# MoE rows turned by crossbar transfers, small sums in front of the roots on GpSimd, slot numbers written once as integers

## The chip, the cores and the metric

The kernel runs on one core of a Trainium2 chip. The metric is device microseconds of one execution of the whole program. The kernel before took 2274.1 us (median of 3 runs, 2268.11 to 2277.15).

## The reference

Tokens `x` (64 sequences of 128) go through an embedding with positions, two transformer layers (causal attention over one head of width 256, feed-forward of width 1024, layer norms), a gated slot attention block with four heads, and a mixture of experts: 8 experts, the 2 best per token, and a shared expert of twice the width.

```python
h = emb[x] + pos
for l in range(2):
    q, k, v = h @ wq[l], h @ wk[l], h @ wv[l]
    attn = softmax(where(causal, q @ k.T / 16, -inf))
    h = layer_norm(h + (attn @ v) @ wo[l])
    h = layer_norm(h + relu(h @ wup[l] + bup[l]) @ wdown[l] + bdown[l])
h = h + gated_slot_attention(rms_norm(layer_norm(h)))   # swish q, k, v; log-sigmoid gate; scans; softmax; swish; rms_norm; w_o
x = layer_norm(h)
scores = softmax(x @ router_w)                           # 8 experts
top_scores, top_idx = top_k(scores, 2)
routed = sum(s_e * ((silu(x @ gate_w[e]) * (x @ up_w[e])) @ down_w[e]) for the two e of top_idx)
shared = (silu(x @ shared_gate_w) * (x @ shared_up_w)) @ shared_down_w
out = h + shared + routed
```

What matters here is that every token's normalised row `x` is needed three times: by the router, by the shared expert, and, scattered by expert, by the routed experts.

## The kernel before

**Numbers.** Products that need more than 16 bits are made from pairs: a float32 operand is written as a high float16 half and a low float16 half (the operand minus the high half), weights are scaled by 64, and a product is three float16 matmuls (high by high, high by low, low by high; `passes`). Some small products, the router's among them, are float32 matmuls.

**First stage.** 8192 tokens are 32 groups of two sequences (256 tokens). A group passes through some 130 steps in five instruction streams (TensorE "P", ScalarE "A", VectorE "D", GpSimd "G", and transfers issued by SyncE "S"). Each step is a row of a table with an estimated length, what it waits for, and what must be done with a buffer before the step of a later group may write it (`layer_rows`, `slot_rows`, `early_rows`). A small list scheduler, `schedule`, runs when the program is built: it turns the table into one fixed order for each engine and gives every product its PSUM bank. So many groups are in flight at once, and a changed length, or a step that goes, moves the order on all engines.

The steps that matter here, for a group g:

- `res./D`: the result of the slot attention is added to the residual in `HO`; `keep_h/S` stores it to HBM, and behind it on the same queue a transfer of zeros clears 2 MB of the table `xs_by_expert` for the next group.
- `fstat/D`, `froot/G`, `fnorm/D`: statistics, inverse root and application of the norm that makes `XN`, float32, 256 tokens by 256 features.
- `mx/P`: four float32 TensorE transposes of `XN` into a PSUM bank (`turn`, L1212). `mx/A`: two copies of the bank, a float32 one to `XF` (L1558) and the high half to `XP` (L1428). `mx/D`: the low half (L1865). `keep_x/S` stores the pair.
- `router/P`: four float32 matmuls with `XF` as the stationary operand and `rw` (8 columns) as the moving one. The trace has two records for each float32 matmul, so eight. Then `router/D`, `choice/D`, `rank/P` (two float16 matmuls with 16 columns, L1374 and L1375), `rank/D`, which makes the slot numbers `rank4` and casts them twice, to `cur4` and to `SIDX`, and `scat/G`, four indirect transfers of `XN` to `xs_by_expert`.
- Every norm (`mstat`, `ostat`, `nstat`, `fstat`; seven a group, with the two layers) ends on VectorE with a small addition of eps to the variance (`stats`, L1700), and GpSimd takes the power of minus one half (`inverse_root`, L1606). The norm inside the slot attention has the same addition as a VectorE step of its own, `root/D` (L1845).

In the last groups' time, when fewer steps are left, the shared expert's products for the first ten groups fill in (`eg`, `eu`, `ed`; `eload/S` and `estore/S` move their rows).

**Later stages.** `tables` turns the counts into tile lists; then 71 tiles of 256 rows are gathered and go through their experts, then the rest of the shared expert, then the results are combined. None of this is touched by the change. TensorE's stream enters it when its first-stage stream is done.

## Time and profile before

| | us |
|---|---|
| median of 3 runs | 2274.1 |
| the profiled execution | 2277.13 |
| span of its trace | 2275.4 |
| first stage on TensorE: first and last start | 65.08 to 1761.02 |
| TensorE busy | 2154.2 (95%) |
| VectorE busy | 1737.2 (76%) |
| ScalarE busy | 1487.4 (65%) |
| GpSimd busy | 1239.1 (54%) |
| granted TensorE clock, mean | 0.979 |

The busy shares are averages over stages with different limits. The chain that ended last is TensorE for 81% of the span. Matmuls overlap, so the length of one record isn't what it costs; the distance from the start of one group of records to the start of the next is.

### The profile page before, as it was taken

The page shows a single profiled execution, that of the slowest core. Times are in us where ns is not written, and L with a number is a line of the kernel's source. Part 1 is how long each engine was busy: PE and PEld are TensorE (multiplying, and loading weights), DVE is VectorE, ACT ScalarE, POOL GpSimd, SP SyncE. Part 2 cuts the span into 40 slices and gives each one's busy share as a digit, 9 for nine tenths or more (in the row PEclk, how much of TensorE's full clock was granted, in tenths as well). Part 3 has the DMA queues.
Part 4 walks back from the last instruction along what each step waited for, and adds up shares of the span by engine and source line. Part 5 has one row for each costly group of instructions (what it writes and reads, how often), then busy time and mean ns, then how long its engine had stood idle before and what let it go on. Part 6 is the DMA issues. An engine that isn't in the chain of part 4 may idle for free.

```text
span 2275.4 us, 52285 instructions
## 1 busy us (share of the span) xinstructions
PE 2154.2 (95%) x18981; PEld 1897.5 (83%) x18981; DVE 1737.2 (76%) x4217; ACT 1487.4 (65%) x3347; POOL 1239.1 (54%) x1349
## 2 busy tenths in 40 slices
PE   3399999999999999999999999999897999999998
PEld 2289888888888888888888888888776888898887
DVE  3466788888888888888888888878887665665777
ACT  3467777777777777777677777676642455554555
POOL 0166555655555655555655555545322666664776
PEclk7599999999999999999999999999999999999999
DMA  5900011222111222111221111223343665744676
GB/s 181 306 15 11 6 53 62 71 73 97 61 66 61 75 84 80 66 62 65 72 103 61 66 62 69 75 86 124 110 158 135 204 182 165 252 126 117 209 223 189
DMA packets 135869, 243.73 MB, mean 107 GB/s; under 512 B 22848, under 2 KB 63744, under 8 KB 135616
## 3 DMA queue, kind: packets, MB, share of 16 engines
q1 hardware_dynamic: 98736, 157.87, 19.8%
q0 software_dynamic: 32400, 81.06, 12.1%
q8 instruction: 155, 2.54, 0.4%
q10 hardware_dynamic: 4480, 1.46, 0.3%
q14 instruction: 98, 0.80, 0.1%
HBM read 137.55 MB, written 138.15 MB: 121 GB/s over the span
## 4 chain that ended last, share of the span: by engine, by line
PE 81%; DVE 7%; DMA 4%; ACT 2%; issue 2%; POOL 1%; SPq 0%; DVEq 0%; ACTq 0%; POOLq 0%
PE bank L1184 36%; PE bank L1274 14%; PE bank L891 7%; PE bank L1212 5%; PE bank L1343 5%; PE bank L941 4%; PE bank L1320 3%; PE bank L1253 2%; DMA arena<-xs_by_expert,ridx 2%; PE bank L1300 1%; PE bank L900 1%; PE bank L1395 1%; ACT arena L975 1%; DVE arena L1023 1%; PE bank L1246 1%
## 5 line engine op out<-in xcount | busy, mean ns | idle before, releaser
L1492 ACT ACTIVATE arena<-bank,bupc 128x256 f32<-128x256 f32 (+1 forms) x1024 | 394.3, 503 | 129.4 <-PE bank L1184 127.7
L1274 PE MATMUL bank<-Wdn,arena 128*128 128x256 f16 x3072 | 372.4, 273 | 0.3 <-DVE arena L1750 0.3
L1184 PE MATMUL bank<-arena,Wup 128*128 128x256 f16 x3072 | 362.2, 273 | 2.0 <-DVE arena L1712 1.5
L1274 PEld LDWEIGHTS bank<-Wdn,arena 128*128 128x128 f16 x3072 | 296.4, 98 | 42.2 <-DVE arena L1750 0.5
L1184 PEld LDWEIGHTS bank<-arena,Wup 128*128 128x128 f16 x3072 | 300.5, 98 | 36.9 <-DVE arena L1712 1.7
L891 PE MATMUL bank<-arena 128*128 128x256 f16 x2760 | 321.6, 273 | 5.1 <-DMA arena<-x_pairs 4.1
L891 PEld LDWEIGHTS bank<-arena 128*128 128x128 f16 x2760 | 270.2, 98 | 38.2 <-DMA arena<-x_pairs 5.8
L1428 ACT ACTIVATE arena<-bank 128x512 f32<-128x512 f32 (+2 forms) x352 | 191.3, 563 | 146.7 <-PE bank L1184 136.3
L1750 DVE TENSOR_TENSOR arena<-arena 128x512 f16<-128x512 f32 x256 | 198.4, 787 | 71.3 <-ACT arena L1492 70.3
L1612 POOL TENSOR_TENSOR arena<-arena,gb 128x512 f32<-128x512 f32 x128 | 163.8, 1279 | 127.5 <-ACT arena L1435 124.8
L1606 POOL TENSOR_TENSOR rstd_m<-vare_m,minus_half 128x2 f32<-128x2 f32 x64 | 66.0, 1030 | 240.8 <-DVE vare_m L1700 240.3
L1660 POOL DMA_INDIRECT xs_by_expert<-arena,cur x128 | 129.3, 1010 | 106.7 <-issue 59.9
L975 ACT ACTIVATE arena<-arena 128x512 f16<-128x512 f32 x115 | 72.4, 630 | 170.8 <-DVE arena L1023 170.3
L1212 PE MATMUL bank<-ident,arena 128*128 128x128 f32 x1152 | 161.4, 275 | 21.1 <-DVE arena L1718 18.1
L1616 POOL TENSOR_TENSOR arena<-arena,gb 128x512 f32<-128x512 f32 x128 | 172.3, 1346 | 9.1
L941 PE MATMUL bank<-arena 128*128 128x256 f16 x1380 | 170.7, 274 | 5.8 <-DVE arena L1028 5.6
L856 POOL DMA_INDIRECT arena<-xs_by_expert,ridx x142 | 135.1, 952 | 71.8 <-issue 42.7
L882 POOL DMA_INDIRECT arena<-y_by_slot,yidx x128 | 133.7, 1044 | 61.7 <-issue 39.1
L1640 POOL TENSOR_TENSOR arena<-arena,bdn 128x512 f32<-128x512 f32 x64 | 83.3, 1301 | 154.0 <-DVE arena L1756 153.7
L1212 PEld LDWEIGHTS bank<-ident,arena 128*128 128x128 f32 x1152 | 133.0, 142 | 26.5 <-DVE arena L1718 19.6
L941 PEld LDWEIGHTS bank<-arena 128*128 128x128 f16 x1380 | 135.1, 98 | 23.2 <-DVE arena L1028 7.2
L1028 DVE TENSOR_TENSOR arena<-arena 128x512 f16<-128x512 f32 x115 | 79.6, 692 | 85.1 <-ACT arena L975 85.1
(219 smaller groups left out, 4735.2 us busy)
## 6 DMA issues: line engine op xcount, KB each, us to landing
xs_by_expert<-zero SPq DMA_DIRECT2D x32, 2048.0 KB, 8.0
y_by_slot<-arena SPq DMA_DIRECT2D x71, 256.0 KB, 2.1
h_rows<-arena SPq DMA_DIRECT2D x32, 256.0 KB, 2.1
x_pairs<-arena SPq DMA_DIRECT2D x32, 256.0 KB, 2.0
arena<-x_pairs SPq DMA_DIRECT2D x32, 256.0 KB, 4.6
arena<-h_rows SPq DMA_DIRECT2D x32, 256.0 KB, 4.7
out<-arena SPq DMA_DIRECT2D x32, 256.0 KB, 2.8
expert_weights<-arena SPq DMA_DIRECT2D x10, 768.0 KB, 5.5
```

The lines of the kernel that those rows point to most:

```text
L856: pool.indirect_dma_start(XR[i % NXR][:, j], None, xs, bass.IndirectOffsetOnAxis(ridx[:, i, j:j + 1], 0)).then_inc(xr_ready[i % NXR], 16)
L882: pool.indirect_dma_start(YG[n % NYG][:, j, c], None, yt, bass.IndirectOffsetOnAxis(yidx[:, k:k + 1], 0)).then_inc(yg_ready[n % NYG], 16)
L891: i = pe.matmul(dst, lhs, rhs, start=(n == 0), stop=(n == len(pairs) - 1))
L941: i = pe.matmul(bank[6 + use % 2][:, j * D:(j + 1) * D], h[:, c, k, j * P:(j + 1) * P], w[:, 2, a, k], start=opens and q == 0, stop=shuts ...
L1184: i = pe.matmul(dst, lhs, rhs, start=(n == 0), stop=(n == len(pairs) - 1))
L1212: i = pe.transpose(ps(g, name)[:, k * GT + j * P:k * GT + (j + 1) * P], src[:, j, k * P:(k + 1) * P], ident[:])
L1274: i = pe.matmul(ps(g, n)[:, j * D:(j + 1) * D], xa[:, k, j * P:(j + 1) * P], wa[:, k], start=q + j + k + p == 0, stop=q == 3 and j == G - ...
L1428: act.activation(dst, ps(g, name)[:] if src is None else src, ACT.Copy, **kw).then_inc(free[BANK[name, g]], 1)
L1492: i = act.activation(dst[:, m], ps(g, n)[:, m * GT:(m + 1) * GT], ACT.Relu, scale=IWS, bias=bupc[:, l, 2 * q + m:2 * q + m + 1])
L1612: pool.tensor_tensor(dst, dst, gb[:, l, n:n + 1].to_broadcast([P, G, D]), ALU.mult).then_inc(pool_step, 1)
L1616: pool.tensor_tensor(dst, dst, gb[:, l, n:n + 1].to_broadcast([P, G, D]), ALU.add).then_inc(sem, 1)
L1750: dve.tensor_tensor(flat(AP[l][(4 * g + q) % NAP][:, 1]), flat(RT[l][q % 2]), flat(AP[l][(4 * g + q) % NAP][:, 0]), ALU.subtract).then_inc ...
```

## The change

The turning of `XN` leaves TensorE. ScalarE (`mh/A`) and VectorE (`ml/D`) make the two float16 halves of `XN` as they lie, token by token, in a new buffer `XNP`. Then SyncE issues two transposing transfers (`mt/S`), each from 128 partitions of 512 float16 numbers, that write `XP`, the turned pair. `XF` is gone; the router takes the pair `XP` and a pair `rwp` made of `rw`, in twelve float16 matmuls. `keep_x/S` waits for the transfers. The additions of eps become GpSimd instructions on two numbers a partition, in front of the power; `root/D` is gone. The slot numbers are cast once, into `SIDX`, and the scatter reads its offsets there. Semaphores of the set-up and of the expert weights are joined, which changes no order. `zsum` gets a wait for the release of the group before.

```diff
-    row("mstat/D", 1.5, ["z/D"], ["m1/A"])
-    row("mroot/G", 1.4, ["mstat/D"])
+    row("mstat/D", 1.2, ["z/D"], ["m1/A"])
+    row("mroot/G", 1.8, ["mstat/D"])
...
-    row("root/D", .2, ["ssq/A"], ["root/G"])
-    row("root/G", .85, ["root/D"], ["res./D"])
+    row("root/G", 1.25, ["ssq/A"], ["res./D"])
...
-    row("fnorm/D", .85, ["froot/G"], ["mx/P", "scat/G"])
-    row("mx/P", .45, ["fnorm/D"])
-    row("mx/A", 1.25, ["mx/P"], ["router/P", "keep_x/S"])
-    row("mx/D", .74, ["mx/A"])
-    row("keep_x/S", 2.5, ["mx/D"])
-    row("router/P", .95, ["mx/A"])
+    row("fnorm/D", .85, ["froot/G"], ["ml/D", "scat/G"])
+    row("mh/A", .62, ["fnorm/D"], ["mt/S"])
+    row("ml/D", 1.1, ["mh/A"])
+    row("mt/S", 3.0, ["ml/D"], ["router/P", "keep_x/S"])
+    row("keep_x/S", 2.5, ["mt/S"])
+    row("router/P", .7, ["mt/S"])
...
+                dve.tensor_scalar(rwp[:, 0], rw[:], WS, None, ALU.mult)
...
+                dve.scalar_tensor_tensor(rwp[:, 1], rw[:], WS, rwp[:, 0], ALU.mult, ALU.subtract)
...
+                def turn_x(g):
+                    if g:
+                        sp.wait_ge(*filled(g - 1, "rl"))
+                        sp.wait_ge(xp_stored, 16 * g)
+                    sp.wait_ge(xn_ready, 2 * g + 2)
+                    for j in range(G):
+                        sp.dma_start(XP[:, :, :, j * P:(j + 1) * P].rearrange("p a k t -> p (a k) t"),
+                                     XNP[:, j].rearrange("p a d -> p (a d)"), transpose=True).then_inc(xm_ready, 16)
...
-                        pe.wait_ge(*taken(g, "mx"))
+                    if stem == "router":
+                        pe.wait_ge(xm_ready, 16 * G * (g + 1))
                         vacant(g, "rl")
                         for j in range(G):
-                            i = products(ps(g, "rl")[:, j * NE:(j + 1) * NE],
-                                         [(XF[:, k, j * P:(j + 1) * P], rw[:, k]) for k in range(KB)])
+                            i = by_token(ps(g, "rl")[:, j * NE:(j + 1) * NE], both(rwp), both(XP), j)
...
-                        act.activation(flat(XF), ps(g, n)[:], ACT.Copy)
-                        take(g, n, flat(XP[:, 0]))
+                        act.wait_ge(xn_ready, 2 * g + 1)
+                        act.activation(XNP[:, :, 0], XN, ACT.Copy).then_inc(mh_made, 1)
...
                 def inverse_root(g, at):
-                    pool.wait_ge(var_ready[at], g + 1)
+                    c = (3 if at[0] in "mo" else 2) * g
+                    var = ssq[:] if at == "r" else NORM[at][1][:, :, 1]
+                    if at == "r":
+                        pool.wait_ge(sq_ready, g + 1)
+                    else:
+                        pool.wait_ge(var_ready[at], g + 1)
+                    pool.tensor_tensor(NORM[at][2][:], var, floor_of["o" if at == "f" else at[0]][:], ALU.add).then_inc(rstd_ready[at], 1)
+                    pool.wait_ge(rstd_ready[at], c + 1)
                     pool.tensor_tensor(NORM[at][3][:], NORM[at][2][:], minus_half[:], ALU.pow).then_inc(rstd_ready[at], 1)
...
-                    link(i)
-                    dve.tensor_scalar(vare[:], mv[:, :, 1], eps, None, ALU.add).then_inc(var_ready[at], 1)
+                    i.then_inc(var_ready[at], 1)
...
-                    if stem == "mx":
-                        dve.wait_ge(*taken(g, n))
-                        dve.tensor_tensor(flat(XP[:, 1]), flat(XF), flat(XP[:, 0]), ALU.subtract).then_inc(xm_ready, 1)
+                    if stem == "ml":
+                        dve.wait_ge(mh_made, g + 1)
+                        dve.tensor_tensor(XNP[:, :, 1], XN, XNP[:, :, 0], ALU.subtract).then_inc(xn_ready, 1)
...
-                        dve.tensor_copy(cur4[:], rank4[:]).then_inc(slot_ready, 1)
-                        dve.tensor_copy(SIDX[:, G * 2 * g:G * 2 * (g + 1)], rank4[:])
+                        dve.tensor_copy(SIDX[:, G * 2 * g:G * 2 * (g + 1)], rank4[:]).then_inc(slot_ready, 1)
```

**TensorE's order, a group in the middle of the first stage.** Before, from the transposes of `XN` (the row with L1212) to the router's matmuls (`rw`); L1246 is the turning of attention weights of another group, L1343 and L1300 belong to slot attention of other groups:

```order
L1246 MATMUL bank7<-ident,arena 128x128 x2
L1212 MATMUL bank5<-ident,arena 128x128 x4
L1184 MATMUL bank2<-arena,Wup 128x256 x12
L1184 MATMUL bank6<-arena,Wup 128x256 x12
L1253 MATMUL bank1<-arena 128x256 x2
L1184 MATMUL bank4<-arena,Wqk 128x256 x12
L1184 MATMUL bank0<-arena,Wqk 128x256 x12
L1184 MATMUL bank3<-Wvo,arena 128x256 x12
L1343 MATMUL bank7<-arena 128x64 x8
L1300 MATMUL bank5<-arena,tri 128x256 x2
L1184 MATMUL bank1<-rw,arena 128x8 x4
```

Now, at the same place, where L1266 is the same turning of attention weights, L1204 the pair products, L1273 the attention's values:

```order
L1266 MATMUL bank2<-ident,arena 128x128 x2
L1204 MATMUL bank1<-arena,Wup 128x256 x12
L1204 MATMUL bank0<-arena,Wup 128x256 x12
L1204 MATMUL bank3<-Wvo,arena 128x256 x12
L1273 MATMUL bank5<-arena 128x256 x2
```

and the router's matmuls (`rwp`) further on:

```order
L1204 MATMUL bank1<-arena,Wup 128x256 x12
L1204 MATMUL bank7<-arena,Wup 128x256 x12
L1204 MATMUL bank5<-rwp,arena 128x8 x12
L1294 MATMUL bank6<-Wdn,arena 128x256 x12
L1232 MATMUL bank0<-ident,arena 128x128 x4
```

The four transposes are gone, and the router has moved behind two more quarters of the feed-forward, to where the rank's two matmuls stood before.

**SyncE's order, a group.** Before, the store of `HO`, the clearing for the next group, the store of the pair:

```order
L1131 DMA h_rows<-arena 128x512
L1138 DMA xs_by_expert<-zero 128x8x512
L1135 DMA x_pairs<-arena 128x1024
```

Now the two transposing transfers stand between the clearing and the store:

```order
L1138 DMA h_rows<-arena 128x512
L1154 DMA xs_by_expert<-zero 128x8x512
L1146 DMA_TRANSPOSE arena<-arena 128x4x128 x2
L1151 DMA x_pairs<-arena 128x1024
```

**GpSimd's order, two roots in a row.** Before:

```order
L1606 TENSOR_TENSOR rstd_f<-vare_f,minus_half 128x2
L1606 TENSOR_TENSOR rstd_o1<-vare_o1,minus_half 128x2
L1629 TENSOR_SCALAR shift_o1<-mv_o1,rstd_o1 128x1 x2
L1640 TENSOR_TENSOR arena<-arena,bdn 128x512
```

Now each power has its addition ahead of it:

```order
L1625 TENSOR_TENSOR vare_f<-mv_f,floor_o 128x2
L1627 TENSOR_TENSOR rstd_f<-vare_f,minus_half 128x2
L1625 TENSOR_TENSOR vare_o1<-mv_o1,floor_o 128x2
L1627 TENSOR_TENSOR rstd_o1<-vare_o1,minus_half 128x2
L1650 TENSOR_SCALAR shift_o1<-mv_o1,rstd_o1 128x1 x2
L1661 TENSOR_TENSOR arena<-arena,bdn 128x512 x2
```

## Rows read from the trace of the kernel before

**Rows 1.** Busy time by stretch: length; then busy us (instructions) of each engine; clock.
```profile
core 0: us, PE busy (x) PEld busy (x) DVE busy (x) ACT busy (x) POOL busy (x), PEclk, DMA share, GB/s
60.00:100.00 40.00, 11.47 (x46) 7.89 (x46) 19.96 (x38) 17.61 (x33) 3.49 (x4) 0.54 0.94 320
1000.00:1100.00 100.00, 100.00 (x893) 88.69 (x891) 83.60 (x230) 74.19 (x174) 57.17 (x64) 1.00 0.21 72
1560.00:1620.00 60.00, 58.31 (x532) 51.46 (x532) 51.37 (x144) 42.29 (x95) 25.82 (x27) 1.00 0.25 91
1620.00:1680.00 60.00, 53.37 (x426) 44.35 (x425) 48.44 (x138) 32.17 (x62) 16.71 (x19) 0.91 0.34 121
1680.00:1740.00 60.00, 51.70 (x469) 45.27 (x468) 52.50 (x142) 16.98 (x33) 16.30 (x17) 0.99 0.45 158
1740.00:1766.00 26.00, 19.77 (x161) 15.77 (x159) 13.50 (x23) 6.88 (x12) 3.82 (x5) 0.96 0.40 133
```

**Rows 2.** TensorE in time, one group's period: start us, us, line, tiles, count.
```profile
1017.97 0.95 PE L1184 MATMUL bank<-rw,arena 128*128 128x8 f32 x8
1018.78 0.41 PE L1246 MATMUL bank<-ident,arena 128*128 128x128 f32 x2
...
1022.62 1.16 PE L1320 MATMUL bank<-arena 64*128 64x128 f32 x16
1023.71 1.49 PE L1274 MATMUL bank<-Wdn,arena 128*128 128x256 f16 x12
1025.03 2.78 PE L1184 MATMUL bank<-arena,Wup 128*128 128x256 f16 x24
1027.65 0.17 PE L1374 MATMUL bank<-member,strict 128*128 128x16 f16 x1
1027.68 0.17 PE L1375 MATMUL bank<-member,ones 128*128 128x16 f16 x1
1027.70 1.47 PE L1274 MATMUL bank<-Wdn,arena 128*128 128x256 f16 x12
...
1034.24 0.60 PE L1212 MATMUL bank<-ident,arena 128*128 128x128 f32 x4
1034.67 2.78 PE L1274 MATMUL bank<-Wdn,arena 128*128 128x256 f16 x24
```

**Rows 3.** SyncE's transfers in time, middle of the stage.
```profile
1011.69 0.32 SPq L1135 DMA_DIRECT2D x_pairs<-arena  x1
1041.67 0.32 SPq L1131 DMA_DIRECT2D h_rows<-arena  x1
1042.04 0.43 SPq L1138 DMA_DIRECT2D xs_by_expert<-zero  x1
1060.00 0.32 SPq L1135 DMA_DIRECT2D x_pairs<-arena  x1
```

**Rows 4.** Transfers by kind: count, KB each, us from issue to landing.
```profile
xs_by_expert<-zero SPq DMA_DIRECT2D x32, 2048.0 KB, 8.0
x_pairs<-arena SPq DMA_DIRECT2D x32, 256.0 KB, 2.0
arena<-x_pairs SPq DMA_DIRECT2D x32, 256.0 KB, 4.6
rw<-in_L_ffn_router_w ACTq DMA_DIRECT2D x1, 8.0 KB, 14.3
```

**Rows 5.** VectorE and GpSimd in time, one norm and its root.
```profile
1013.92 0.25 DVE L1698 BATCH_NORM_AGGREGATE mv_m<-stat_m 128x2 f32<-128x6 f32 x2
1014.20 0.17 DVE L1700 TENSOR_SCALAR vare_m<-mv_m 128x2 f32<-128x2 f32 x1
1014.28 1.29 DVE L1750 TENSOR_TENSOR arena<-arena 128x512 f16<-128x512 f32 x2
...
1014.45 1.06 POOL L1606 TENSOR_TENSOR rstd_m<-vare_m,minus_half 128x2 f32<-128x2 f32 x1 [2.23 <-DVE vare_m L1700]
1015.61 0.50 POOL L1629 TENSOR_SCALAR shift_m<-mv_m,rstd_m 128x1 f32<-128x1 f32 x2
```

**Rows 6.** Last groups: stores of the pair and the router's matmuls.
```profile
1662.12 0.32 SPq L1135 DMA_DIRECT2D x_pairs<-arena  x1
1689.24 0.32 SPq L1135 DMA_DIRECT2D x_pairs<-arena  x1
...
1665.44 0.96 PE L1184 MATMUL bank<-rw,arena 128*128 128x8 f32 x8
1689.46 1.06 PE L1184 MATMUL bank<-rw,arena 128*128 128x8 f32 x8
1712.92 0.96 PE L1184 MATMUL bank<-rw,arena 128*128 128x8 f32 x8
```

**Rows 7.** The end of the first stage: GpSimd's first gather, TensorE's first turn of stage two.
```profile
1732.15 1.01 POOL L856 DMA_INDIRECT arena<-xs_by_expert,ridx  x1 [7.49 <-DVE widx L1110]
...
1764.60 1.09 PE L900 MATMUL bank<-ident,arena 128*128 128x128 f32 x8 [0.78 <-DVE arena L1924]
```

More of the change, by code:

```diff
@@ L79, in layer_rows @@
     row("dn/D", .72, ["dn3/P", "hr/G"], ["o1/A"])
-    row("ostat/D", 1.5, ["dn/D"], ["o1/A"])
-    row("oroot/G", 1.4, ["ostat/D"])
+    row("ostat/D", 1.2, ["dn/D"], ["o1/A"])
+    row("oroot/G", 1.8, ["ostat/D"])
     row("o1/A", .85, ["oroot/G"], ["x.1/P", "z.1/D"] if l == 0 else [("res./D", NHS)])
@@ L92, in row @@
         rows.append((at, us, list(after), [(x, 1) if isinstance(x, str) else x for x in gone]))
-    row("nstat/D", 1.5, ["o3.1/G"], ["norm/D"])
-    row("nroot/G", .85, ["nstat/D"], ["norm/D"])
+    row("nstat/D", 1.2, ["o3.1/G"], ["norm/D"])
+    row("nroot/G", 1.25, ["nstat/D"], ["norm/D"])
     row("norm/D", .85, ["nroot/G"], ["gx/P"])
@@ L134, in slot_rows @@
     row("osw/D", .72, ["otanh/A"])
-    row("ssq/A", 1.3, ["osw/D"], ["root/D"])
+    row("ssq/A", 1.3, ["osw/D"], ["root/G"])
     row("ot/P", .45, ["osw/D"])
@@ L155, in slot_rows @@
     row("rank/P", .3, ["choice/D"])
-    row("rank/D", 1.35, ["rank/P"], ["scat/G"])
+    row("rank/D", 1.8, ["rank/P"], ["scat/G"])
     row("scat/G", 6.0, ["rank/D", "fnorm/D"])
@@ L190 @@
 SHUTS |= {f"{n}/D": n for n in ("gx", "q", "k", "fv0", "fv1", "A0", "A1", "gz", "B0", "B1", "o", "ot")}
-SHUTS |= {"decay/D": "D", "st/A": "st", "gp/A": "gp", "res./D": "w", "mx/A": "mx", "router/D": "rl", "rank/D": "rk"}
+SHUTS |= {"decay/D": "D", "st/A": "st", "gp/A": "gp", "res./D": "w", "router/D": "rl", "rank/D": "rk"}
 SHUTS |= {"el0/D": "eg0", "em0/D": "eu0", "el1/D": "eg1", "em1/D": "eu1", "ey/D": "ey"}
@@ L331, in build @@
         minus_half = sb("minus_half", [P, G])
+        floor_of = {at: sb(f"floor_{at}", [P, G]) for at in "monr"}
         zmax = sb("zmax", [P, G * HEADS])
@@ L427, in build @@
         BT = cut(2).rearrange("p (a c t) -> p a c t", a=2, c=4)
-        PPT, XF = (feat(cut()) for _ in range(2))
+        PPT = feat(cut())
+        XNP = cut().bitcast(F16).rearrange("p (j a d) -> p j a d", j=G, a=2)
         O, TO, HO, XN = (tok(cut()) for _ in range(4))
@@ L528, in build @@
         yg_scaled = sem("y_weighed")
-        var_ready = {at: sem(f"variance_ready_{at}") for at in NORM}
+        var_ready = {at: sem(f"variance_ready_{at}") for at in NORM if at != "r"}
         rstd_ready = {at: sem(f"rstd_ready_{at}") for at in NORM}
@@ L584, in att_dst @@
             return Wao[:, a, k]
+        NSET = 4 * NL + 5
         steps = [0]
@@ L1407, in do @@
                         early(g, n, stem, q)
-                    elif stem in ("mx", "router", "rank"):
+                    elif stem in ("router", "rank"):
                         moe(g, n, stem)
@@ L1546, in slot @@
                     elif stem == "ssq":
-                        after(var_ready["r"], g)
+                        after(rstd_ready["r"], 2 * g)
                         act.wait_ge(os_ready, g + 1)
@@ L1553, in moe @@
                 def moe(g, n, stem):
[L1554 to L1559 removed]
+                    if stem == "mh":
+                        after(xm_ready, 16 * G * g)
+                        act.wait_ge(xn_ready, 2 * g + 1)
+                        act.activation(XNP[:, :, 0], XN, ACT.Copy).then_inc(mh_made, 1)
                     elif stem == "rexp":
@@ L1857, in slot @@
                     elif stem == "fnorm":
-                        past(g - 1, "mx")
+                        after(xn_ready, 2 * g)
                         after(xs_stored, 16 * G * 2 * g)
```

85 lines of the change are left out of this document (41 added, 44 removed).

## The prediction

> **What bounds the kernel now.** I read the busy times by stretch first. In the middle of the first stage TensorE is busy for the whole 100 us at full clock, VectorE 84, ScalarE 74, GpSimd 57 [rows 1]. The reader is to see that nothing but TensorE's own work sets the pace there: the group period is 48.3 us (1011.69 to 1060.00, [rows 3]), and no idle time of TensorE is inside it. The two ends differ. From 60 to 100 us TensorE works 11.5 of 40 us, at about half clock; the first group runs alone and each latency shows. From 1560 to 1766 us TensorE is idle 22.9 us (1.7, 6.6, 8.3 and 6.2, [rows 1]), as the last groups thin out, and one stretch has a clock of 0.91. Then I read TensorE in time, to price its steps by the distance between starts [rows 2], then SyncE's queue and landings [rows 3, 4], then the end of the stage. There the gathers of stage two are issued at 1732.15, and TensorE turns their rows only at 1764.60, after its own first-stage stream [rows 7]. So what ends the stage is TensorE's stream, not the tables, with some 25 us to spare once the transfer has landed. Stage two isn't touched; it starts earlier or later by what the first stage gives.
>
> **TensorE's work.** Removed: four transposes, 0.43 us (1034.24 to 1034.67, a turn of the same kind, [rows 2]). The router before: 0.81 us for eight records (1017.97 to 1018.78). The router after: twelve float16 matmuls with a full load of weights and 8 columns. The trace shows no run of such, so it is bounded. Below: the rank's two, with 16 columns, start 0.03 us after one another and the next group 0.02 us later, 0.03 us each, 12 x 0.03 = 0.33 us rounded. But these are two alone, whose loads could be fetched ahead. Above: a float16 matmul with 256 columns takes 0.109 us (24 in 2.62 us, 1025.03 to 1027.65), 12 x 0.109 = 1.31 us. The nearest run of records with few columns is L1320, sixteen in 1.09 us (1022.62 to 1023.71), 0.068 us each, 12 x 0.068 = 0.82 us; those are float32 with 128 columns, so a little dear. I take 0.65 us, below that row and far above the pair. A group saves 0.43 + 0.81 - 0.65 = 0.59 us, 32 groups 18.9 us.
>
> The Trainium skill ("TensorE: Matmul & The Clock Gate", section on the wait of 56 ns) has a floor of about 25 ns between matmuls however few the columns, and about 62 ns for each when the sequencer decodes them by its own program. The rank's pair agrees with the first figure; as an estimate from that page, twelve take 0.3 us by the one and 0.74 us by the other, and the saving would be 30 or 16 us.
>
> **The transfers in the steady part.** The chain of `XN` now goes through a copy on ScalarE, a subtraction on VectorE and two transfers on SyncE, and TensorE waits for them in front of the router; behind that wait stands all of its stream. The low half is ready where the pair was stored before, about 1011.7 [rows 3], as both orders have the subtraction at the same place, and the router now stands where the rank stood, 1027.65 [rows 2]. The cover is 16 us. The price of two transposing transfers of 128 KB each isn't in the trace. Below: 2.0 us, the plain store of 256 KB. Above: 14.3 us, the router's weights, 8 KB in elements of a few bytes, where the pieces and not the bytes decide [rows 4]. I take 4.6 us, a load of 256 KB onto SBUF, the nearest in destination. Even the upper end is under the cover. The clearing ahead on the same queue lands 8.0 us after issue [rows 4] and is issued 18 us ahead of the pair (1042.04 to 1060.00, [rows 3]), so it is out of the way. The cost in the middle is nothing, hidden by 16 us of other groups' matmuls; without that cover it would be the whole landing, 32 times.
>
> **The transfers at the end.** In the last groups the cover is thin: from the store of the pair to the router it is 3.3 us and 0.2 us (1662.12 to 1665.44, 1689.24 to 1689.46, [rows 6]). Before, this stretch had 0.4 us of TensorE and two copies ahead; now one copy ahead and the landing behind. So each of the last five or six groups has its router 4 us or so later. The shared expert's products fill most of it, since TensorE's idle time there is only 22.9 us in 206, and the delays of successive groups overlap in part. I take +4 us, one such delay in full; bounds 0 and six delays of 4.6 us, 28 us. SyncE's queue at the end also has loads and stores of the early rows ahead of some of the transfers; that is inside these bounds.
>
> **The sums in front of the roots.** VectorE loses an instruction a norm, 0.08 to 0.11 us of its queue (the aggregates end at 1014.17, the next group starts at 1014.28, [rows 5]), plus the root's own and a cast: seven and two, about 0.9 us a group. ScalarE loses one of two copies. Both have idle time in the middle, so this gives nothing there. GpSimd gains seven additions: between 0.23 us (a TENSOR_SCALAR on one number, two in 0.50) and 1.06 us (the power) [rows 5]; I take 0.35 with its wait. That is 2.5 us a group on an engine busy 57 of 100, hidden while its chains have slack. Where they haven't, the first group's way in and the last group's way out, a root is later by 0.35 less 0.1: some six roots, +1.5 us; bounds -0.5 and +6. One cast less in front of the scatter is worth 0.08 us and is hidden by the 25 us of spare at the end.
>
> **Sum.** -18.9 + 4 + 1.5 = -13.4 us on the profiled execution's 2277.1, which is 2263.7. That execution stands 3.0 us above the median of the runs, so on the runs' scale 2274.1 - 13.4 = 2260.7; I say 2261.
>
> **Rivals.**
>
> A, the transfers are slow (ends slower). If a transfer is made block by block, the two with four blocks of 128 by 128 each take longer than the end's cover. For it: the 14.3 us row, where small pieces decide. Against it: nothing in the middle would show. At 10 us, 5.4 above my value, it is paid in the last groups: five more delays of 5.4 us are 27 us, so -13.4 + 27 = +13.6 us, 2288. It decides from about 7 us on, where five delays of 2.5 us eat the gain. Beyond 16 us it is paid in the middle as well, 32 us for each us over: at 18 us, 64 us and more, above 2330.
>
> The Trainium skill ("VectorE: DVE Perf Modes", section "The three transpose paths" and its rules for authors) gives 390 ns for a 128 by 128 transpose on TensorE and 1309 ns by the crossbar, and advises TensorE where PSUM will do as destination. As an estimate, eight blocks in series would take 10.5 us, which is rival A. For TensorE the trace shows less than its figure, four blocks in 0.43 us with their neighbours [rows 2].
>
> B, the short matmuls aren't short. At 0.109 us each the router takes 1.31 us, the saving is 0.43 + 0.81 - 1.31 = -0.07 us a group; the sum is 2 + 4 + 1.5, 7.7 us slower, 2282. The run of L1320 at 0.068 speaks against it. Or the saving comes and is lost in waits of the new order, VectorE being busy at 84 with little in hand: then the end's terms are left, 2274 to 2280.
>
> C, they cost what the rank's pair costs. 12 x 0.03 gives 0.33 us, 0.91 a group and 29 us, less 5.5: 2250.6.
>
> **Chances.** About 0.5%, 11.4 us, is what a measurement of this kernel can tell from no change, so the line for faster is 2262.7. The forecast (0.6 to 0.8 us a router, transfers inside the cover): 0.42, its own range 2255 to 2268, three quarters of it faster, a quarter the same. C 0.20, faster. B with lost gain 0.16, counted as the same. A 0.17, slower, and 0.05 for transfers past the middle's cover. Faster 0.20 + 0.32 = 0.52, same 0.10 + 0.16 = 0.26, slower 0.22. For 8 in 10 the range is 2246 to 2292: it holds the forecast, C, B and most of A.
>
> **What the profile of the changed kernel would show.** TensorE's busy time in a stretch of the middle still whole, the period 47.7 us instead of 48.3; the twelve router matmuls 0.65 us from start to start; the landing of the transposing transfers near 4.6 us and no wait of TensorE for them in the middle; between 1540 and the end of the stage some waits for them, and the stage's end near 1751. The additions on GpSimd at 0.2 to 0.4 us. The forecast is wrong if TensorE waits in the middle, if the landing is over 7 us, or if the router's twelve are under 0.4 or over 0.9 us. A longer idle time in the end can also bring the clock down for a few us more, as 0.91 shows there now [rows 1]; that is in the range, not in the sum.

## The result and the profile after

The changed kernel takes 2298.05 us (median of four runs, 2294.46 to 2300.03), the kernel before 2275.62 us in the same session. The ratio is 1.0102, with a 95% interval of 1.0075 to 1.013: 1% slower, 22 us. The prediction had 2261 us and called slower with 0.22; the time lies above its range of 2246 to 2292, too.

The profiled execution took 2297.98 us with a span of 2296.3 us, against a span of 2275.4 us before. The busy times by stretch answer to [rows 1] (columns: stretch, length, then busy us and instructions of PE, PEld, DVE, ACT and POOL, the clock, the DMA share, GB/s):

```profile
60.00:100.00 40.00, 11.11 (x46) 7.65 (x46) 20.64 (x39) 18.09 (x34) 3.54 (x4) 0.54 0.97 340
1000.00:1100.00 100.00, 98.14 (x893) 86.16 (x892) 79.86 (x218) 73.60 (x175) 61.75 (x78) 1.00 0.24 75
1560.00:1620.00 60.00, 50.63 (x446) 42.94 (x445) 48.19 (x129) 36.88 (x83) 31.51 (x41) 0.97 0.44 157
1680.00:1740.00 60.00, 59.16 (x577) 52.73 (x575) 52.44 (x130) 24.37 (x48) 10.78 (x16) 1.00 0.54 178
400.00:1400.00 1000.00, 973.74 (x8769) 851.92 (x8768) 781.01 (x2098) 724.38 (x1723) 619.11 (x779) 0.99 0.25 78
```

The second line is the one to stop at. The middle had a TensorE without a gap; now it has gaps, 26 us of idle time in the 1000 us from 400 to 1400. The same 1000 us of the kernel before:

```profile
400.00:1400.00 1000.00, 1000.00 (x8898) 884.91 (x8897) 841.03 (x2295) 747.45 (x1778) 576.49 (x642) 1.00 0.21 73
```

What TensorE waits for is one step away. From 400 to 1400 us it waits for VectorE's L1732 (the low half of a pair), in the rows of L1204, and VectorE's own longest wait in the same time is for a transfer (who waited, for whom; us in total, times, the longest):

```profile
PE bank L1204 <- DVE arena L1732: 26.3, 20, 2.6
DVE arena L1727 <- DMA xs_by_expert<-arena,SIDX: 83.0, 20, 5.4
```

The kernel before has neither row in these 1000 us. L1727 is `apply` on VectorE, here the last norm of a group, `fnorm`. It writes `XN`, and the scatter of the group before still reads `XN`; the guard is `after(xs_stored, 16 * G * 2 * g)`, unchanged by the diff. The guard was always there and never held. VectorE, GpSimd and SyncE in time, one group of the kernel after (start us, duration us, engine, line, operation; in brackets the idle time before it and its releaser):

```profile
1002.90 1.51 POOL L1681 DMA_INDIRECT xs_by_expert<-arena,SIDX  x1 [1.74 <-issue]
...
1007.34 1.45 POOL L1681 DMA_INDIRECT xs_by_expert<-arena,SIDX  x1 [0.30 <-issue]
1008.81 0.21 POOL L1625 TENSOR_TENSOR vare_f<-mv_f,floor_o 128x2 f32<-128x2 f32 x1
1009.09 0.72 POOL L1627 TENSOR_TENSOR rstd_f<-vare_f,minus_half 128x2 f32<-128x2 f32 x1
...
1013.49 0.73 DVE L1727 TENSOR_SCALAR arena<-arena,mv_f,rstd_f 128x256 f32<-128x256 f32 x2 [3.41 <-DMA xs_by_expert<-arena,SIDX]
...
1014.80 0.68 DVE L1732 TENSOR_TENSOR arena<-bank,arena 128x512 f16<-128x512 f32 x1
...
1004.33 0.32 SPq L1138 DMA_DIRECT2D h_rows<-arena  x1
1004.69 0.43 SPq L1154 DMA_DIRECT2D xs_by_expert<-zero  x1
1023.78 2.50 SPq L1146 DMA_TRANSPOSE arena<-arena  x2
1027.53 0.32 SPq L1151 DMA_DIRECT2D x_pairs<-arena  x1
```

The root is there at 1009.81 (1009.09 and 0.72), VectorE, which follows its planned order, stands idle, and the norm starts at 1013.49, 6.15 us after the last of the four scatters was issued (1007.34). L1732, for which TensorE waits, stands behind the norm in VectorE's order. In the kernel before the same two steps stand like this:

```profile
983.26 1.00 POOL L1660 DMA_INDIRECT xs_by_expert<-arena,cur  x1 [0.30 <-issue]
...
987.12 0.97 POOL L1660 DMA_INDIRECT xs_by_expert<-arena,cur  x1 [0.31 <-issue]
...
993.72 0.43 SPq L1138 DMA_DIRECT2D xs_by_expert<-zero  x1
...
997.11 0.74 DVE L1707 TENSOR_SCALAR arena<-arena,mv_f,rstd_f 128x256 f32<-128x256 f32 x2
```

Ten us lay between the last scatter's issue and the norm (987.12 to 997.11), and the 2 MB of zeros were issued 6.6 us behind the last scatter. After, the zeros are issued at 1004.69, between the first and the second scatter. So two things changed at once in this spot: the scatter is late in the group, since router, choice and rank in front of it moved with the router, and it is now under way together with the zeros.

The gaps cost more than their own length. Here is one of them, with the busy times around it and TensorE in time:

```profile
450.00:500.00 50.00, 47.41 (x416) 40.77 (x416) 36.62 (x100) 34.47 (x83) 28.49 (x36) 0.97 0.26 75
472.50:475.00 2.50, 2.50 (x14) 1.85 (x15) 2.46 (x11) 1.56 (x6) 1.82 (x2) 0.57 0.00 0
...
472.45 2.41 PE L1204 MATMUL bank<-arena,Wup 128*128 128x256 f16 x12 [2.59 <-DVE arena L1732]
474.65 2.26 PE L1204 MATMUL bank<-Wvo,arena 128*128 128x256 f16 x12
```

Behind the gap of 2.59 us the granted clock was 0.57, and twelve products took 2.20 us from start to start (472.45 to 474.65), where twelve of the same shape take 1.31 in [rows 2] (24 in 2.62). From 400 to 1400 us three stretches of 50 us stand at 0.97 and the others at 1.00. An estimate from these rows: the 24 products behind the gap took 4.30 us (472.45 to 476.75, where the next group starts) instead of 2.62, so three such falls cost 5 us, on top of the 26 us of idle time.

The router and its transfers, which the prediction was mostly about, did well (TensorE in time):

```profile
1036.75 2.79 PE L1204 MATMUL bank<-arena,Wup 128*128 128x256 f16 x24
1039.38 0.45 PE L1204 MATMUL bank<-rwp,arena 128*128 128x8 f16 x12
1039.68 1.47 PE L1294 MATMUL bank<-Wdn,arena 128*128 128x256 f16 x12
```

And the transposing transfers, by their line: count, ns shortest, median and longest; below, from issue to landing of one.

```profile
L1146 SPq DMA_TRANSPOSE arena<-arena x64: 1201/1261/2298, 333.7 to 1749.6; - x64
...
DMA to landing us min/median/max: 2.4/2.5/4.2
```

The twelve products take 0.30 us from start to start. Each transfer lands 2.5 us after its issue. The two are issued one behind the other, so the pair is there 3.75 us after the first issue (1023.78, where the store that waits for both starts at 1027.53). No row has TensorE waiting for them in the middle; only SyncE does, 26.1 us in 20 times from 400 to 1400 us, in front of its own store of the pair.

### The profile page after: what moved, and what is told of

It reads as the page before. It is cut to its first block, busy times and chain, and to the rows that moved or that the text cites. A ratio compares the mean times of both kernels' runs of the same rounds, so it can differ in the third digit from the quotient of the medians.

```text
span 2296.3 us, 52258 instructions
## 1 busy us (share of the span) xinstructions
PE 2135.3 (93%) x18981; PEld 1867.3 (81%) x18981; DVE 1666.2 (73%) x3963; ACT 1472.9 (64%) x3315; POOL 1303.7 (57%) x1577
## 3 DMA queue, kind: packets, MB, share of 16 engines
q0 software_dynamic: 32400, 81.06, 12.4%
## 4 chain that ended last, share of the span: by engine, by line
PE 60%; DVE 12%; DMA 10%; issue 7%; POOL 6%; ACT 2%; DVEq 0%; SPq 0%; ACTq 0%; POOLq 0%
PE bank L1204 26%; PE bank L898 7%; PE bank L1294 7%; DMA xs_by_expert<-arena,SIDX 7%; PE bank L1363 5%; PE bank L948 4%; POOL xs_by_expert L1681 4%; PE bank L1340 3%; PE bank L1273 2%; PE bank L1232 2%; POOL arena L889 2%; DVE arena L1841 1%; DMA arena<-xs_by_expert,ridx 1%; DVE arena L1732 1%; PE bank L1320 1%
## 5 line engine op out<-in xcount | busy, mean ns | idle before, releaser
L1204 PE MATMUL bank<-arena,Wup 128*128 128x256 f16 x3072 | 368.4, 275 | 40.3 <-DVE arena L1732 31.6
L1204 PEld LDWEIGHTS bank<-arena,Wup 128*128 128x128 f16 x3072 | 298.1, 99 | 89.2 <-DVE arena L1732 37.4
L1444 ACT ACTIVATE arena<-bank 128x512 f32<-128x512 f32 (+2 forms) x320 | 173.5, 552 | 136.6 <-PE bank L1204 96.5
L1770 DVE TENSOR_TENSOR arena<-arena 128x512 f16<-128x512 f32 x256 | 199.6, 781 | 39.8 <-ACT arena L1508 39.6
L1681 POOL DMA_INDIRECT xs_by_expert<-arena,SIDX x128 | 150.6, 1177 | 128.7 <-issue 93.6
L1232 PE MATMUL bank<-ident,arena 128*128 128x128 f32 x1024 | 142.3, 275 | 19.3 <-DVE arena L1738 18.0
L1204 PE MATMUL bank<-arena 128*128 128x128 f32 (+1 forms) x992 | 130.6, 283 | 13.5 <-DVE arena L1807 5.7
L1232 PEld LDWEIGHTS bank<-ident,arena 128*128 128x128 f32 x1024 | 119.3, 142 | 28.4 <-DVE arena L1738 19.1
```

Source lines behind the costliest of these rows:

```text
L1204: i = pe.matmul(dst, lhs, rhs, start=(n == 0), stop=(n == len(pairs) - 1))
L1232: i = pe.transpose(ps(g, name)[:, k * GT + j * P:k * GT + (j + 1) * P], src[:, j, k * P:(k + 1) * P], ident[:])
L1444: act.activation(dst, ps(g, name)[:] if src is None else src, ACT.Copy, **kw).then_inc(free[BANK[name, g]], 1)
L1681: pool.indirect_dma_start(xs, bass.IndirectOffsetOnAxis(SIDX[:, k:k + 1], 0), XN[:, j], None).then_inc(xs_stored, 16)
L1770: dve.tensor_tensor(flat(AP[l][(4 * g + q) % NAP][:, 1]), flat(RT[l][q % 2]), flat(AP[l][(4 * g + q) % NAP][:, 0]), ALU.subtract).then_inc ...
```

## The experiments

**One mend for the wait: a second buffer.** The kernel after, in the same order, with two buffers for the normed rows:

```diff
-        O, TO, HO, XN = (tok(cut()) for _ in range(4))
+        O, TO, HO = (tok(cut()) for _ in range(3))
+        XNB = [tok(cut()) for _ in range(2)]
...
-                        after(xs_stored, 16 * G * 2 * g)
-                        apply(g, "f", HO, XN, xn_ready)
+                        after(xs_stored[g % 2], 16 * G * 2 * (g // 2))
+                        apply(g, "f", HO, XNB[g % 2], xn_ready)
```

> The changed kernel, every instruction in the same order, but with two buffers for the normalised rows, so that the norm of group g waits for the scatter of group g-2 and not of g-1. Theory 1 (the new order puts the scatter of group g-1 right in front of the norm of group g, which overwrites the rows the scatter still reads; VectorE waits 107.8 us in total for its landing, and what stands behind it on VectorE reaches TensorE late): that wait goes to nearly nothing, TensorE is whole again in the middle (973.7 of 1000 us now), the group period is 47.4 us, and the time is 2298 less about 27 in the middle less some 15 at the end, 2250 to 2262. Theory 2 (the additions moved to GpSimd and the transfers' latency make the loss): nothing changes, 2290 to 2298.

Measured: 2236.17 us (2234.31 to 2239.84), ratio to the kernel before 0.9816 (0.977 to 0.9862). That is 62 us less than the kernel after and 41 us less than the one before (2277.22 us when the two were measured together). It is 14 us below the expected range. The wait went as expected; between the marks of the table further down, groups 5 to 24 gained 34 us, the last groups 20 and the start 7, where 27 in the middle and 15 at the end had been reckoned. From 400 to 1400 us:

```profile
400.00:1400.00 1000.00, 1000.00 (x9095) 881.74 (x9095) 804.21 (x2175) 752.49 (x1797) 638.63 (x802) 1.00 0.25 79
```

Full again, with 9095 matmuls in the same time in which the kernel before does 8898; a group has as many in both (the router's twelve for eight, and four transposes less). No row has VectorE waiting for the scatter, and the norm starts on time (GpSimd, then VectorE):

```profile
1028.11 1.44 POOL L1683 DMA_INDIRECT xs_by_expert<-arena,SIDX  x1 [0.30 <-issue]
...
1030.74 0.74 DVE L1729 TENSOR_SCALAR arena<-arena,mv_f,rstd_f 128x256 f32<-128x256 f32 x2
```

With one buffer it could not have started there: it is 2.63 us after the issue (1028.11 to 1030.74). The scatter was no faster: in the three later runs that have the second buffer, the zeros in their old place and a landing on their page, its median was 6.5 or 6.6 us.

**The late order alone.** The kernel before, with one word of the planner's table changed, so that the router is planned behind the store of the pair:

```diff
-    row("router/P", .95, ["mx/A"])
+    row("router/P", .95, ["keep_x/S"])
```

> The kernel before, without any of the change, but the planner is told that the router comes after the store of the pair, which only moves the router, the rank and the scatter back in the order, to about where the changed kernel has them. Theory 1: the same wait of VectorE for the scatter's landing appears, 4 us in each group, 60 to 130 us in total, and the kernel becomes slower than before, 2283 to 2300, with no crossbar transfer and no addition on GpSimd in it. Theory 2: the order alone costs nothing, 2270 to 2280.

Measured: 2351.49 us (2346.23 to 2354.02), ratio 1.0311 (1.0263 to 1.0359). No transfer turns anything here, no sum moved, and the kernel is 74 us slower than the one before, measured beside it (2277.22). That is 51 us above the expected range: the direction was right and the size much too small. VectorE's waits at the norm over the whole span, then TensorE's for VectorE from 400 to 1400 us:

```profile
DVE arena L1707 <- issue: 80.9, 22, 5.0
DVE arena L1707 <- DMA xs_by_expert<-arena,cur: 27.8, 6, 6.0
...
PE bank L1184 <- DVE arena L1712: 31.2, 20, 2.8
```

The busy times of the same 1000 us:

```profile
400.00:1400.00 1000.00, 968.75 (x8514) 850.56 (x8512) 782.00 (x2198) 715.20 (x1699) 548.00 (x616) 0.99 0.20 70
```

In the waits the reader is to see the word "issue": for 22 of the norms the profile found no releaser and books the idle time to nobody. That these are the same wait for the scatter isn't in the row; the next run shows it. The late order also brings the scatter beside the zeros, as in the kernel after (GpSimd, SyncE and VectorE in time; then the scatter's median from issue to landing, here and in the kernel before):

```profile
1016.34 1.06 POOL L1660 DMA_INDIRECT xs_by_expert<-arena,cur  x1 [5.31 <-issue]
...
1020.27 0.97 POOL L1660 DMA_INDIRECT xs_by_expert<-arena,cur  x1 [0.30 <-issue]
...
1017.70 0.43 SPq L1138 DMA_DIRECT2D xs_by_expert<-zero  x1
...
1026.41 0.73 DVE L1707 TENSOR_SCALAR arena<-arena,mv_f,rstd_f 128x256 f32<-128x256 f32 x2 [3.26 <-issue]
...
xs_by_expert<-arena,cur POOLq DMA_INDIRECT x128, 6.7
xs_by_expert<-arena,cur POOLq DMA_INDIRECT x128, 2.4
```

The norm follows the last scatter's issue by 6.14 us, one of the norms booked to "issue". So this run is the late order and the collision together, and not the lateness by itself.

**The late order with two buffers.** The same kernel, and the second buffer of the first experiment (two semaphores of the weights' preparation are one here, to have one for the buffer):

> The kernel before with the late router (one predecessor of the router changed in the planner's table, 2351 us alone) and two buffers for the normed rows. Theory: what the late order cost was the norm's wait for the scatter, and two buffers take it away: 2275 +- 10 us, with no wait of VectorE at the norm for the scatter and TensorE at 1000.00 us of 1000 or close to it between 400 and 1400 us. Rival (a late router costs on TensorE itself, or through the rank tables and the softmax, not through the scatter): 2330 to 2350.

Measured: 2278.39 us (2271.55 to 2280.81), ratio 1.0018 (1.0002 to 1.0034). The 73 us over it are gone, with the router as late as before:

```profile
400.00:1400.00 1000.00, 1000.00 (x8898) 882.85 (x8898) 849.32 (x2301) 739.16 (x1776) 572.87 (x640) 1.00 0.21 73
```

The scatter is as slow as without the second buffer (median 6.7 us to landing), and VectorE has no wait at the norm. A late router costs next to nothing on TensorE or through the rank's tables (0.2%, 4 us, at the edge of what can be told); its cost was the wait in front of the overwriting of rows that the scatter still reads.

**Two buffers in the kernel before.** The control for the first experiment:

> The kernel before with two buffers for the normed rows and nothing else (two of its semaphores are one, to have one for the second buffer). Theory: the norm did not wait for the scatter in the kernel before, so a second buffer has no wait to take away: 2277 +- 5 us. Rival (the 41 us that two buffers won are theirs and not the turning's, a wait of the planner's order that was there in both kernels): 2235 to 2255.

Measured: 2275.07 us (2267.39 to 2284.55), ratio 1.0003 (0.9978 to 1.0028), and the stores of h stand 48.324 us apart, as before. (This distance is called the period from here on: the mean from the store of group 5 to that of group 21. The kernel after has 48.976 us, the first experiment 47.299.) Without the late order there was no wait to take away; the 41 us are not the buffer's.

**The other mend: the zeros out of the way.** The kernel after with its one buffer, and the next group's zeros issued behind the store of the pair instead of behind the store of h:

```diff
                         keep_h(g)
-                        if g + 1 < NG:
-                            sp.wait_ge(xs_zeroed, 16 * (g + 1))
-                            clear(g + 1)
...
                         keep_x(g)
+                        if g + 1 < NG:
+                            sp.wait_ge(xs_zeroed, 16 * (g + 1))
+                            clear(g + 1)
```

> The changed kernel, but the clearing of 2 MB for the next group is issued behind the store of the pair, some 20 us later, not behind the store of the residual. Theory 1 with its second half (the scatter now runs at the same time as the clearing, 2 us after its issue, and lands in about 6 us instead of 2.4): the landing goes back to under 3.5 us, VectorE's wait falls from 4.3 us a group to 1 or 2, and TensorE's idle time in the middle falls from 26 to under 10 us of 1000; 2270 to 2285. If the collision does not matter: the wait stays at 4 us a group, 2293 to 2300.

Measured: 2242.67 us (2240.4 to 2245.38), ratio 0.9841 (0.9796 to 0.9887). That is 27 us below the expected range of 2270 to 2285: the wait shrank more than expected, and TensorE bears what is left. GpSimd and VectorE in time:

```profile
1027.10 1.44 POOL L1681 DMA_INDIRECT xs_by_expert<-arena,SIDX  x1 [0.30 <-issue]
...
1030.06 0.74 DVE L1727 TENSOR_SCALAR arena<-arena,mv_f,rstd_f 128x256 f32<-128x256 f32 x2 [0.24 <-DMA xs_by_expert<-arena,SIDX]
```

The wait from 400 to 1400 us, and the scatter's median from issue to landing:

```profile
DVE arena L1727 <- DMA xs_by_expert<-arena,SIDX: 7.8, 21, 1.5
...
xs_by_expert<-arena,SIDX POOLq DMA_INDIRECT x128, 2.9
```

Order, buffer and scatter are those of the kernel after. The norm still waits for the scatter, but 0.37 us a time (7.8 over 21) instead of 4.15 (83.0 over 20), and it follows the last scatter's issue by 2.96 us instead of 6.15. So the zeros beside it cost the scatter some 3 us of landing (2.9 us here; 6.5 to 6.7 in the runs that have the late scatter, the zeros beside it and a landing on their page), and TensorE can bear the wait that is left: it is busy for 1000.00 of the 1000 us. At the end of the stage the move has a price: the last scatter stands behind the zeros once, for 19.2 us.

```profile
POOL xs_by_expert L1681 <- DMA xs_by_expert<-zero: 19.2, 1, 19.2
```

**The same move in the kernel before.**

> The kernel before with one move: the zeroing of the next group's slots issued behind the store of the turned rows instead of behind the store of h. Theory: before, nobody waited for the scatter, so the zeroing's place costs and gives nothing in the middle; at the end of the stage the last group's scatter may wait for it: 2275 +- 8 us. Rival (the place of the zeroing was worth 55 us by itself, whatever the order): 2230 to 2250.

Measured: 2281.49 us (2274.68 to 2289.48), ratio 1.0023 (1.0002 to 1.0044). The period stays at 48.324 us; the last seven groups take 239.0 us instead of 228.3. Where nobody waits for the scatter, the place of the zeros in the middle is worth nothing.

**Both mends.**

> The kernel after with both mends: two buffers for the normed rows, and the zeroing of the next group's slots issued behind the store of the turned rows. Theory: each of the two takes the same wait away, so both together give what the better one gave, 2236 +- 5 us, and the scatter lands in 2.4 to 3 us again with nobody waiting for it. Rival (the collision of scatter and zeroing costs something else too, the queue of SyncE or the early experts' loads): 2215 to 2229.

Measured: 2243.64 us (2240.44 to 2247.38), ratio 0.9876 (0.9845 to 0.9907). The period is 47.299 us, to the last digit that of the second buffer alone, so both mends take the same wait. The time is some 7 us longer and missed the expectation by 3 us; the period being the same, the difference stands at the two ends. The prices of the moved zeros at the stage's end fit that, but no run takes them apart.

**The chain of router and rank first.** The kernel after, with the planner told that router, choice, rank and scatter of a group are due 60 us earlier:

```diff
+        if at in ("router/P", "router/D", "choice/D", "rank/P", "rank/D", "scat/G"):
+            return PACE * g - rest[at] - 60.0
```

> The changed kernel, but the planner gives the router, the choice, the rank and the scatter a higher rank, so that they come about 12 us sooner after the residual; nothing else is edited, though the order around them moves. Theory 1: the scatter is landed long before the next norm, the wait goes, 2245 to 2262. Theory 2: the additions on GpSimd and the transfers are still there, 2285 to 2300. A third outcome, 2262 to 2285, would say that the wait was one part and the thin end of the stage the other.

Measured: 2268.31 us (2264.48 to 2271.16), ratio 0.9959 (0.994 to 0.9978). This is the third of the expected outcomes. The wait for the scatter is gone, TensorE is busy 995.12 of the 1000 us and the period is 47.823 us. So the order can cure what the order did, at a price: the last seven groups take 249.2 us, where the kernel after takes 240.7. It tells less than the others, since so many steps move.

**The sums alone.** The kernel before with the additions in front of the roots on GpSimd, and nothing of the turning:

```diff
-                    dve.tensor_scalar(vare[:], mv[:, :, 1], eps, None, ALU.add).then_inc(var_ready[at], 1)
+                    i.then_inc(var_ready[at], 1)
...
+                    pool.tensor_tensor(NORM[at][2][:], var, floor_of["o" if at == "f" else at[0]][:], ALU.add).then_inc(rstd_ready[at], 1)
+                    pool.wait_ge(rstd_ready[at], c + 1)
```

> The kernel before with one part of the change alone: the additions in front of the roots stand on GpSimd (with their numbers in the planner's table). The turning, the router in float32 and both casts of the slot numbers are as before. Theory (what lost the time is the norm's wait for the scatter of the group before, made by the turning's new order): no such wait here, and an addition on GpSimd took 0.2 us after, as on VectorE, so 2277 +- 6 us, with TensorE waiting no more than before between 400 and 1400 us. Rival (the additions on GpSimd are a cost of their own, one step more on the chain through each root, six roots a group): 6 x 0.2 us x 32 groups would be up to +38 us, 2290 to 2315.

Measured: 2267.97 us (2265.44 to 2272.54), ratio 0.9979 (0.996 to 0.9998). A little faster, at the edge of what can be told and 3 us below the expected range; a cost of the additions is ruled out; the period goes from 48.324 to 48.242 us.

**The turning without the sums.** The kernel after with two buffers, and the additions back on VectorE:

> The kernel after with two buffers for the normed rows (as in the run of 2236 us) and the additions in front of the roots back on VectorE: so the turning with its short router, and one cast. Theory: the gain is the router's, about 1.02 us a group of the period and what the end of the stage gives; the additions are worth nothing: 2236 +- 6 us. Rival (the freed VectorE is what gave the time beyond the forecast): 2245 to 2260.

Measured: 2240.4 us (2238.33 to 2242.08), ratio 0.9864 (0.9834 to 0.9893); period 47.347 us. The turning has the gain nearly alone: 2275.07 to 2240.4, 35 us, beside the kernel before with the same two buffers. The sums add about 4 us to that (2240.4 to 2236.17, from two sessions); alone they gave 6 us. Both are small beside the spread of the kernel before in one session, 23 us.

**TensorE's price of the router.** The kernel after with two buffers, the router's products done four times over:

```diff
-                            i = by_token(ps(g, "rl")[:, j * NE:(j + 1) * NE], both(rwp), both(XP), j)
+                            for again in range(4):
+                                i = by_token(ps(g, "rl")[:, j * NE:(j + 1) * NE], both(rwp), both(XP), j)
```

> The kernel after with two buffers for the normed rows (2236 us) and the router's 12 short products done four times over the same bank: 36 more short products a part, 144 of 128x8 more a group. Theory: with the wait gone TensorE is the bound from 400 to 1400 us, and each product costs the 0.025 us of its row (12 in 0.30 us), so 36 x 4 x 0.025 = 3.6 us a group if the 12 are one part's, or 0.9 us a group if they are all four parts': 32 x 0.9 = 29 us, 2265 +- 8 us, or 32 x 3.6 = 115 us, 2350 +- 15 us. Rival (the router was not on the bounding engine's time, the gain came from the transposes and the float32 copy that went): under 2245 us.

Measured: 2263.57 us (2261.23 to 2266.25), ratio 0.9954 (0.9939 to 0.997), 27.4 us above the run that it was made from. The 48 products take 1.21 us from start to start, and the period rises by 0.907 us, from 47.299 to 48.206:

```profile
1072.72 1.35 PE L1206 MATMUL bank<-rwp,arena 128*128 128x8 f16 x48
1073.93 1.47 PE L1296 MATMUL bank<-Wdn,arena 128*128 128x256 f16 x12
```

36 products more at 0.025 us are 0.90 us: with the wait gone each piece of TensorE's time is paid in full.

**The planner told of the second buffer.** `("scat/G", 2)` for `"scat/G"` at the norm, 0.3 us for the router:

> The kernel after with two buffers for the normed rows (2236 us), and the planner told of it: the norm of a group waits for the scatter two groups back, and the router stands at 0.3 us instead of 0.7. Theory: no wait was left at the norm, so only the order at the end of the stage can change: 2233 +- 8 us. Rival (the planner still held the norm back for the scatter and each group lost time by it): 2215 to 2225.

Measured: 2244.26 us (2239.7 to 2246.47), ratio 0.9872 (0.984 to 0.9905), with the period at 47.300 us. Nothing was left to win in the middle, and the end of the stage came out somewhat longer; the last seven groups take 233.1 us instead of 221.1. The expectation missed by 3 us. The best kernel is the first experiment's, 2236.17 us.

## Why the prediction was wrong

The start of SyncE's store of h marks each group in each trace. From those marks (group 5, 24 and 31), the first turn of stage two and the span, in us:

| stretch | before | after | after, two buffers | late order | late order, two buffers |
|---|---|---|---|---|---|
| to group 5 | 558.4 | 559.5 | 552.1 | 560.7 | 554.7 |
| groups 5 to 24 | 917.1 | 932.0 | 898.2 | 962.7 | 917.8 |
| groups 24 to 31 | 228.3 | 240.7 | 221.1 | 252.9 | 222.7 |
| to stage two | 60.8 | 52.4 | 52.1 | 67.3 | |
| stage two on | 510.8 | 511.7 | 510.4 | 508.6 | |

(The last column's final two stretches are 578.3 together.) Before to after is +1.1, +14.9, +12.4, -8.4 and +0.9, which is the span's 20.9. The loss stands in the groups' period, in the middle and on into the last groups, where the forecast had a gain.

- **The step that failed: "The cost in the middle is nothing, hidden by 16 us of other groups' matmuls".** As far as it goes, it was right: the pair of transfers was issued at 1023.78, and TensorE's router came at 1039.38, 15.6 us on; the pair had landed at 1027.53. But the cover was counted for one waiter alone, TensorE in front of the router. The same move puts router, choice, rank and scatter later in the group, and somebody waits for the end of that chain: the norm of the next group, which overwrites `XN`. Before, there were 10 us between the last scatter's issue and that norm. I had named what stands behind the router on TensorE and not what its last follower, the scatter, still holds. The late order alone (2351.49) and the same with two buffers (2278.39) show it, and on the changed kernel the two buffers take back 62 us. The sign "TensorE waits in the middle" that the prediction had named as one of being wrong came true, but through VectorE and not through the transfers.
- **The zeros were looked at for the wrong transfer.** The prediction found the clearing 18 us ahead of the pair of transfers, "so it is out of the way". It was out of their way, and in the middle of the scatter's. Issued elsewhere, it gives 55 us (2298.05 to 2242.67). Neither cause is enough by itself to be named the loss: late and collision-free leaves TensorE whole in the middle (2242.67 us), and so does late and colliding with a second buffer (2236.17 us).
- **The router's twelve: 0.65 us forecast, 0.30 us measured** (1039.38 to 1039.68), the term of rival C, and outside the bounds of 0.4 to 0.9 us that I gave for the forecast to hold. The row of the rank's pair was the near one (same type, few columns): from the first of the two to the next group it is 0.05 us, 0.025 us each, so twelve come to 0.30 us and not to the 0.33 that the prediction wrote for 12 x 0.03. I went by L1320 with its 128 columns in float32. The Trainium skill's floor of about 25 ns between matmuls ("TensorE: Matmul & The Clock Gate", section "Wait — 56ns, not 53.3ns?") was in the text; the trace agrees, 0.025 us each for 12 and for 48, and the estimate of 62 ns each, 0.74 us, does not hold here. By the rows, four transposes 0.43, plus 0.81, less 0.30 is 0.94 us a group; the period of the kernel with two buffers is 1.02 us shorter (48.324 to 47.299). Of the other 0.08 us, 0.05 is the sums' (47.347 to 47.299 with them); 0.03 us stays unexplained. The steady gain was mis-sized too: 0.59 us a group forecast, 1.02 measured where nothing waits. Even with the wait mended the forecast of 2261 us would have been 25 us too high.
- **The transfers: 4.6 us forecast for the pair, 3.75 us measured, 2.5 us each.** Rival A is out. The estimate of 10.5 us from the Trainium skill's crossbar figure ("VectorE: DVE Perf Modes", section "The three transpose paths") is nearly three times what the trace shows for the pair of 128x512 in float16.
- **The end: +4 us forecast.** Where the wait is mended the end is shorter: from the last store of h to stage two 52.1 us instead of 60.8. In that kernel TensorE's loads of weights wait once for these transfers, for 1.1 us at 1607 us. So no delay of 4 us is to be seen. Why the end got shorter by more than the saved products explain is not shown: the order there changed as well.
- **The sums: +1.5 us forecast, and 4 to 6 us gained** (2267.97 against 2273.97 of the kernel before in that session, and 2236.17 against 2240.4 from two sessions, each at the edge of what a measurement tells). The addition takes 0.19 to 0.21 us on GpSimd where VectorE is not in the way, with 0.35 taken.
- **The rivals.** B had one clause for this, a saving "lost in waits of the new order", priced at 2274 to 2280 at most. It is the right family, with neither place nor price. No rival had a sum that a wait of the new order makes the kernel slower.

With the wait seen and mended, the sum was near: 32 x 0.94 is 30 us, where the turning with two buffers won 35 and the whole change with two buffers 41. What the wait itself would cost was not to be had from that sum: 62 us on the changed kernel, 73 on the one with the late order alone.

## What to carry to other kernels

When a step moves later in a planned order, follow its chain to the last instruction and ask which buffer that one still reads and who overwrites it next; the guard is already in the code and costs nothing until the distance is gone. Write down the distance, in the trace of before, between the last reader and the next writer of each buffer on the moved chain, and compare it with the landing beside whatever else the queues send at that time. If TensorE is the bound, price short products by the row of the same type and size, even if it has only two of them: every 0.025 us of it showed in the period.

## What the runs showed of the hardware

- Twelve float16 matmuls of 128x8 with a new load of weights each start 0.025 us apart, and so do 48; the records' summed time (0.45 us for 12) is longer than their start-to-start time (0.30 us).
- A pair of crossbar transfers, 128x512 float16 within SBUF, takes SyncE 1.26 us each to issue (0.32 us for a plain store); each lands 2.5 us after its issue, the pair 3.75 us after the first.
- A row scatter of four indirect transfers, issued over 6 us by GpSimd, is through 2.96 us after its last issue when the zeros are elsewhere, and 6.15 us after it when 2 MB of zeros were issued on SyncE's queue among them; the medians of one transfer's landing are 2.4 and 2.9 us against 6.5 to 6.7; the zeros' landing rose too, from 8.0 us [rows 4] to 9.1 us.
- Behind a gap of 2.59 us in TensorE's work the granted clock was 0.57 and then 0.75 for 2.5 us each (472.50 to 477.50), and 1.00 after. It fell also behind gaps of 2.38 and 2.07 us (at 670.38 and 868.34), and stayed at 1.00 behind gaps of 2.28 and 2.13 us (at 572.41 and 770.77); so the length of the last gap alone doesn't decide it.
- An addition of 128x2 on GpSimd takes 0.19 us in most norms and 0.55 us in the median of the one in front of `mroot`, where VectorE runs its 128x512 subtraction of L1770 (1027.96 to 1028.62) over the addition's 1028.13 to 1028.68. The Trainium skill ("SBUF — State Buffer", section "SBUF: two separate sides") has GpSimd blocked while VectorE holds the port pair that they share; these rows would agree with it, and no run here takes the two apart.
